# Wide 32-bit products in place of narrow bf16 ones among the unread matmuls of a first attention

### What does this kernel compute?

```python
x = x + attn_a(layernorm(x))      # 16 heads of 8 elements, L = 1024, D = 128
x = x + ffn(layernorm(x))         # 512 hidden features, weights mixed from 8 experts by a gate
x = x + attn_b(layernorm(x))      # 16 heads of 64 elements, causal, 2 null keys
x = x + ffn(layernorm(x))

def attn_a(x):                    # x: (4, 1024, 128)
    q, k, v = split_heads(x @ w_qkv)
    attn = q @ k.T * Dh ** -0.5 + phi_bias(L)   # log(exp(-|pos_i - pos_j|) + 1e-8)
    return merge_heads(softmax(attn) @ v) @ w_proj + b_proj
```

### What was edited?

`keep_busy` multiplied 48 rows of bf16 by 512 columns. Its calls in the lead, in steps 1 to 3 and around the last output are now `fill`: an identity of 128 x 128 in 32 bits times columns of a 32-bit tile, 384 columns in each of the 14 lead steps (before: two products of 512 from the sixth step on) and in the steps 1 to 3, 512 columns after the lead. Two such products are new at the start of the attention, ahead of its first score product, and seven at the end of the projection block. The unread products in the last steps of the loop (psM) stay as they are.

```diff
+A_UNREAD = 7
@@ end of the projection's TensorE program
             m.matmul(psT[:, 0:HB * NNULL], halves[:], sq[:].rearrange("p h n -> p (h n)"), start=True, stop=True)\
              .then_inc(s["null_summed"], 1)
+            for _ in range(A_UNREAD):
+                m.matmul(psT[:, 512:1024], t["identf"][:], xnT[:, 0:512], start=True, stop=True)
@@ attend_a
-    SPARE = 6
-    SPARE_FROM = 5
-    SPARE_EACH = 2
+    FILL = 384
@@
+            def fill(out, cols, count=1):
+
+                for _ in range(count):
+                    mm.matmul(out[:, 0:cols], t["identf"][:], near[:].rearrange("p t e -> p (t e)")[:, 0:cols],
+                              start=True, stop=True)
@@
             pe.wait_ge(consts, 16 * A_CONSTS)
+            fill(psS[2], 512, 2)
             for u in range(LEAD):
                 free_for(u)
                 max_score(u, 0)
                 max_score(u, 1).then_inc(use_ready, 1)
                 if u == FIRST_TURN:
                     turn_max(0)
-                if u >= SPARE_FROM:
-                    keep_busy(psS[2][:], 1, SPARE_EACH)
-            keep_busy(psS[2][:], 1, SPARE)
+                fill(psS[2], FILL)
+            fill(psS[2], 512)
@@
                 elif g < LAG and g > 0:
-                    keep_busy(psO[:], 0, SPARE_EACH)
+                    fill(psO, FILL)
@@
             pe.wait_ge(exp_done, len(scored))
-            keep_busy(psS[0][:], 0, 4)
+            fill(psS[0], 512)
             turn_out(NPAIR - 1)
-            keep_busy(psS[0][:], 0, 8)
+            fill(psS[0], 512, 2)
```

### What did one profiled run look like?

How to read it: one execution, slowest core, us unless ns; L and a number is a source line. 1 busy time by engine, 2 the same in 40 slices (tenths; PEclk the granted TensorE clock), 3 DMA queues, 4 the chain that set the end, 5 groups by cost and what they waited for, 6 DMA issues and landing times. The chain is left out here.

```text
span 602.5 us, 16378 instructions; the slowest of 8 cores (598.8 to 602.5 us)
## 1 busy us (share of the span) xinstructions
PE 535.3 (89%) x6425; PEld 336.7 (56%) x6425; DVE 463.1 (77%) x841; ACT 420.5 (70%) x839; POOL 299.4 (50%) x417
## 2 busy tenths in 40 slices
PE   4399999999999997969779999998879999999886
PEld 2133233323333445544347889895449789899744
DVE  4696999999998035758886899966995798995465
ACT  2506988898889714437762988896785588889451
POOL 4124556755675412506742656563880356565063
PEclk9655999999999987879897999998999799999968
DMA  5421201211210056004462000002165000000700
GB/s 120 140 52 27 57 18 44 65 45 41 61 25 22 2 187 233 1 3 90 83 115 50 3 5 3 4 4 64 22 115 111 1 5 3 5 3 3 272 9 17
DMA packets 30155, 32.04 MB, mean 53 GB/s; under 512 B 7293, under 2 KB 24839, under 8 KB 29455
## 3 DMA queue, kind: packets, MB, share of 16 engines
q1 hardware_dynamic: 29913, 30.81, 20.4%
q10 hardware_dynamic: 168, 0.20, 0.1%
HBM read 21.63 MB, written 1.84 MB: 39 GB/s over the span
## 5 line engine op out<-in xcount | busy, mean ns | idle before, releaser
L953 ACT ACTIVATE aa_prob<-aa_psS 128x512 f32<-128x512 f32 x256 | 139.1, 597 | 26.8 <-PE aa_psS L1046 24.0
L967 DVE TENSOR_REDUCE aa_mx<-aa_psM 128x2 f32<-128x1024 f32 x128 | 148.8, 1217 | 9.7 <-PE aa_psM L1054 9.2
L1863 POOL TENSOR_TENSOR tb_lo<-tb_full,tb_hi 128x512 f16<-128x512 f32 x64 | 74.0, 1157 | 71.4 <-ACT tb_full L1811 70.8
L1811 ACT ACTIVATE tb_hi<-b_psS 128x512 f16<-128x512 f32 x144 | 88.0, 611 | 30.0 <-PE b_psS L1705 24.6
L1354 DVE TENSOR_REDUCE tb_nm<-b_psM 128x1 f32<-128x512 f32 (+7 forms) x128 | 92.1, 751 | 12.6 <-PE b_psM L1331 11.1
L1054 PE MATMUL aa_psM<-aa_k,aa_q 48*128 48x512 bf16 x256 | 82.4, 420 | 11.5 <-DMA aa_k<-parts 9.0
L1704 PE MATMUL b_psS<-tb_qa,tb_ka 128*128 128x128 f16 x576 | 89.5, 222 | 2.4 <-DMA tb_qb<-tb_turned 0.6
L1705 PE MATMUL b_psS<-tb_qb,tb_kb 94*128 94x128 f16 x576 | 89.1, 222 | 0.0
L1811 ACT ACTIVATE tb_full<-b_psS 128x512 f32<-128x512 f32 x144 | 88.1, 612 | 0.0
L1046 PE MATMUL aa_psS<-aa_q,aa_k 51*128 51x512 bf16 x256 | 83.6, 396 | 4.3 <-ACT aa_prob L953 3.6
L1884 DVE TENSOR_TENSOR tb_lo<-tb_full,tb_hi 128x512 f16<-128x512 f32 x80 | 56.1, 701 | 17.5 <-ACT tb_full L1811 16.8
(11 more groups left out here) (261 smaller groups left out, 1131.9 us busy)
## 6 DMA issues: line engine op xcount, KB each, us to landing
tw<-in_tw_dram SPq DMA_DIRECT2D x2, 2048.0 KB, 13.2
perm<-in_perm_dram SPq DMA_DIRECT2D x8, 256.0 KB, 3.2
tb_kb<-tb_ka SPq DMA_DIRECT2D x8, 256.0 KB, 4.3
tb_ka<-tb_ka SPq DMA_DIRECT2D x8, 256.0 KB, 3.8
tb_qa<-in_tw_dram SPq DMA_DIRECT2D x1, 2048.0 KB, 10.7
tb_ka<-in_tw_dram SPq DMA_DIRECT2D x1, 2048.0 KB, 15.9
parts<-pa_parts SPq DMA_DIRECT2D x3, 512.0 KB, 3.0
tb_qb<-tb_qa SPq DMA_DIRECT2D x6, 256.0 KB, 3.5
```

The source lines that it names most:

```text
L953: nc.scalar.activation(prob[:, g % RING, h, :], psS[n % 3][:], ACT.Exp).then_inc(exp_done, 1)
L967: v.tensor_reduce(mx[:, part, :, tile], buffer_of(("max", u))[:].rearrange("p (h q) -> p h q", h=2), AX.X, ALU.max, negate=True).then_inc( ...
L1811: a.activation(to[:, r, :], psS[(par + u) % 2][:], ACT.Exp).then_inc(s["exp_done"], 1)
L1863: p.tensor_tensor(lo[:, r, :], full[:, r, :], hi[:, r, :], ALU.subtract).then_inc(s["lo_pool"], 1)
```

### How fast was the old version?

| what | value |
|---|---|
| measured runs | 616.11, 604.28, 616.18 us |
| the profiled execution's own time | 604.61 us |
| its span (slowest core; the others 598.8 to 602.1 us) | 602.5 us |
| mean granted TensorE clock of that core | 0.915 |
| PE, DVE, ACT, POOL busy | 535.3, 463.1, 420.5, 299.4 us |
| last product of the projection ends | 17.94 us |
| first product of the attention starts | 26.97 us |
| first product with the values starts | 53.46 us |
| granted clock at 30 to 50 us, 50 to 60 us, 60 to 80 us | 0.50, 0.57, 1.00 |
| DVE busy in 80 to 120 us (of 40 us) | 38.57 us |
| last unread product of the attention ends | 214.94 us |

### What did the forecast say?

The prediction took VectorE's maxima as the bound, and TensorE wherever its clock is at half. It summed 604.3 - 5 (start) - 1.3 (end) + 1 (clock fall) = 599 us, range 595 to 612 us.

### Faster or slower?

Run time went down by 0.91%.

The kernel after the change took 598.6 us (median of 6 runs, 598.03 to 607.27) beside 604.34 us before. The ratio is 0.9909, with a 95% interval of 0.9895 to 0.9924. In a second set of runs it was again 0.9909 (0.9877 to 0.9941). Now and then one die of the chip runs disturbed, at a lower clock, which lengthens a run by some per cent; the ratios leave such runs out except for four mildly disturbed ones (612.8 us of the kernel before, 608.5 us without the seven fillers, 607.8 us twice with the narrow ones at the end), which widen four of the intervals, and the times given for the experiments leave out all of them.

A forecast was written before the change was run, and what follows sets the result against it.

The forecast's parts named there:

- First term: Start of the attention through the lead: with the clock up, the twenty-second maximum starts at 53.6 to 54.5 us, not 59.31; about 5 us less.
- the hole of 3.07 us before them: Step from lead to main loop: VectorE waits 3.07 us for TensorE before the fifteenth maximum at 48.02 us.
- the twenty-one maxima ahead of it: From 28.6 us, nearly back to back: 21 x 1.14 us, and about 1 us for small work and longer fillers.
- The delay of 1 us by the two new products at the front: Start of the attention: the two new wide products stand on the path, about 1 us later; counted in the 5 us.
- the forecast's own bound of 1.02 us for one: One 32-bit filler product of 512 columns over 128 rows takes at most 1.02 us at the full clock.
- The fillers of the lead hidden under VectorE, at no cost: Lead: 384 filler columns beside two score products take about 1.1 us at full clock, hidden under VectorE's 1.14 us.
- Second term: End of the attention: wide fillers keep the clock up, worth 1 to 1.5 us of some 3.4; 1.3 in the sum.
- Third term: Idle between the seven and the two may let the clock fall for a few us, doubling fillers and scores; 1 us off.
- The way to slower: Fillers don't lift the clock: 14 lead steps take about 2.1 us each, ending near 618 us; slower by over 2%: 0.05.

### Why the predicted time was right, and the cause behind it half wrong

**The main cause.** The kernel fell from 604.34 to 598.6 us (ratio 0.9909). Up to the attention's output projection, with which the next layer opens, it gained 4.8 us (means of the eight cores in one profiled execution of each kernel, as all stage times here). Of these, 3.2 us lie before the last output: unread narrow products that stood on the path (4.3 us dearer than a kernel without any) were exchanged for wide ones that cost as much (4.4 us) but lift the clock, which gives back 3.3 us. The other 1.5 us come from the wide ones at the end, which keep the clock up into the next layer. The first part is not a net gain of the clock: with no fillers at all the kernel ran at half clock until 52 to 55 us (by core), and no difference in time could be told (ratio 0.9894, interval 0.981 to 0.998). With the three wide ones at the end and none at the start it took 597.1 us, beside 599.0 us for the changed kernel on the same chip, though the intervals of the two ratios overlap; the mean clock of the first was 0.93, of the second 0.95.

**The forecast of 599 us, a gain of 5.3 us.** The time came within 0.4 us of it, in part by luck. The sum had three terms: 5 us less at the start, 1.3 us less at the end, 1 us more for a fall of the clock. Taken as two places, it had 4 us before the last output and 1.3 us behind it; measured were 3.2 and 1.5 us. What was missing in the first place came back behind the next layer's opening, where the mean span gained another 1 us that nobody had forecast. There the code is the same in all kernels, and from the next layer's gate to the end their profiles differ by up to 3 us (370.0 to 373.2 us); the cause of the 1 us was not traced.

**First term: 5 us at the start, credited to the clock.** This is the step that failed. The forecast took the 11.3 us between the fifteenth and the twenty-second maximum, and the hole of 3.07 us before them, as the price of half clock. Of that way, 3.1 us were twelve narrow fillers: taking them out of the old kernel, with the clock still at 0.50, brought the twenty-second maximum and the next layer 3.1 us nearer. Without any filler at the start, nineteen maxima ran back to back at half clock. The term was also too large, even less the 1 us for a fall: from the last product of the projection to the last output, 194.2 us became 190.9. At the twenty-second maximum itself (55.5 us, before 58.7) it was 3.2 us too. The forecast had the twenty-one maxima ahead of it take 25 to 25.9 us from the first one's start; they took 26.6 us.
- What the clock gives: against the kernel without fillers, the first four steps of the main loop (from the first score product to the first product with the values) took 5.54 us instead of 6.55, and the way from the first values to the last output 156.4 us instead of 158.7: 3.3 us.
- What the wide fillers cost: the first product for a maximum came 1.6 us later and the lead took 2.8 us longer than without fillers: 4.4 us. The two nearly cancel.

**The delay of 1 us by the two new products at the front.** It was 1.9 us (26.5 to 28.4 us). By the forecast's own bound of 1.02 us for one, two could take 2 us: the pair takes 1.9 us at the full clock, and took 2.7 to 3.5 us on the four cores where the clock fell under it.

**The fillers of the lead hidden under VectorE, at no cost.** Missed, though the step was sized well: TensorE's took 1.17 us against VectorE's 1.14 us, so TensorE paced the lead and lost the two tiles by which it can run ahead. Where the clock held, the lead took 17.6 us against 15.0 us without fillers. Of these 2.6 us the filler behind the lead is 0.9, and the other 1.7 us are the fourteen in its steps.

**Second term: 1 to 1.5 us at the end.** Right. From the last output to the attention's output projection it took 9.4 us before and 7.85 us after; with the narrow ones put back it was 9.4 us again, and the layer's first twenty products took 4.48 us where the clock held and 6.90 us where it fell.

**Third term: 1 us off, should the clock fall between the seven fillers in the wait and the two that end it.** Right in kind: it did so on four of eight cores, at a cost of 0.8 to 1.6 us before the first product for a maximum. Without the seven it fell on all eight cores and the next layer came about 1 us later.

**The way to slower, fillers that don't lift the clock.** It did not happen, but it is real: with 48 rows in place of 128 in the same products the clock stayed at 0.50 until about 70 us and the kernel took 615.7 us.

The error of the first term's cause did not show in the time, since a filler gone and a filler that lifts the clock bring about the same here.

### What carries over to other kernels?

When unread products stand in a stretch at half clock, first ask what the stretch takes without them: run it with none, since a stage bound by another engine may not need the clock. Weigh a filler in the order of the engine's work by its own length, and keep it where the stretch behind it is bound by TensorE at once, as at the end here (0.9 us each; with the three at the end as the only fillers the stretch took 7.8 us, without any 9.15). A higher mean clock is no measure of the gain.

### What did the runs show of the hardware?

- How many rows the fillers use decided about the clock, with their type, columns and number equal: at 128 rows the clock was at 1.00 in the lead (from 31 us on, core 7), at 48 rows it was 0.50 with TensorE busy 10.00 of 10.00 us. The Trainium skill ("TensorE: Matmul & The Clock Gate", "What's actually happening") has the gate set by how busy the array has recently been. Busy in the sense of the profile's rows was not enough here; the measurement decides.
- The fall depends on the core: with one and the same program the clock fell on four of eight cores in one execution of the changed kernel and on six of eight in another, and on five of eight at the end with narrow fillers. The same section of the Trainium skill ("TensorE: Matmul & The Clock Gate") calls the window in which activity is watched free-running, which the spread over the cores agrees with.
- Idle time is not needed for a fall: with the narrow products put back at the end, the clock of core 3 was 1.00 up to 211.8 us and 0.50 from 211.9 us, and TensorE was busy all the time from 206 to 213.1 us, from 208.7 us on mostly with narrow products.
- A wide filler that is hidden at full clock costs 0.89 us of VectorE's time in each lead step at half clock (core 0 of the kernel with fillers in the wait, the lead and the end only), so fillers meant to hold the clock make a fall dearer.
